# Node loop of a tree feed-forward layer: batches of eight pairs, rounds of 32, weight transfers issued 3, 3 and 2 by three engines

**Profile.** One profiled execution on the slowest core, in us unless ns is written; L12 is line 12 of the kernel. 1 busy time (PEld: TensorE's weight loads), 2 busy tenths in 40 slices (PEclk: granted clock), 3 DMA queues, 4 the chain that ended last, 5 costly groups with the idle time before them and its releaser, 6 DMA issues. The chain is left out here.

```text
span 3993.2 us, 54272 instructions
## 1 busy us (share of the span) xinstructions
PE 3093.4 (77%) x16522; PEld 2324.2 (58%) x16523; DVE 1978.7 (50%) x7508; ACT 1443.0 (36%) x4365; POOL 2085.0 (52%) x2268
## 2 busy tenths in 40 slices
PE   8799478387699677786787887787787787778777
PEld 3343254246455366676676676676676676666666
DVE  6655322557223455454545545545545555554543
ACT  0265130010023144443444444444344444344443
POOL 0000110203200277777777777777777777777774
PEclk9899789569899889889988888889888988898889
DMA  4220133015441333333333333333333333333332
GB/s 151 85 94 32 32 115 129 19 46 165 136 160 46 120 106 105 106 106 105 105 107 105 106 106 106 106 106 106 105 105 106 105 105 107 106 105 105 105 106 72
DMA packets 198369, 403.38 MB, mean 101 GB/s; under 512 B 43707, under 2 KB 92867, under 8 KB 195524
## 3 DMA queue, kind: packets, MB, share of 16 engines
q0 software_dynamic: 103424, 279.19, 23.9%
q1 hardware_dynamic: 80836, 114.47, 8.6%
q10 hardware_dynamic: 13824, 6.30, 0.6%
HBM read 392.84 MB, written 6.95 MB: 100 GB/s over the span
## 5 line engine op out<-in xcount | busy, mean ns | idle before, releaser
L1801 POOL DMA_INDIRECT table_rows<-in_tables,row_i x2048 | 1950.3, 952 | 639.9 <-issue 617.7
L1832 PE MATMUL psum<-pick_diag,table_rows 128*128 128x128 f32 x4096 | 840.9, 289 | 80.2 <-DMA table_rows<-in_tables,row_i 79.8
L1834 PE MATMUL psum<-table_rows,pick_diag 128*128 128x128 f32 x4096 | 831.5, 286 | 0.0
L1832 PEld LDWEIGHTS psum<-pick_diag,table_rows 128*128 128x128 f32 x4096 | 666.2, 205 | 90.6 <-DMA table_rows<-in_tables,row_i 90.4
L1834 PEld LDWEIGHTS psum<-table_rows,pick_diag 128*128 128x128 f32 x4096 | 662.2, 203 | 0.0
L1914 ACT ACTIVATE pick_diag<-ident,w 128x128 f32<-128x128 f32 x2064 | 630.4, 390 | 0.0
L1855 PE MATMUL psum<-ring,kv 128*128 128x128 f32 x2238 | 418.8, 365 | 221.1 <-ACT ring L1923 221.1
L1855 PEld LDWEIGHTS psum<-ring,kv 128*128 128x128 f32 x2238 | 388.6, 271 | 255.9 <-ACT ring L1923 255.9
L2053 DVE TENSOR_TENSOR r<-r 128x1 f32<-128x1 f32 x123 | 20.0, 162 | 852.3 <-PE psum L1858 852.3
L1820 PE MATMUL psum<-kv,ring 128*128 128x512 f32 (+3 forms) x648 | 284.9, 573 | 93.0 <-ACT kv L1908 82.2
L1850 PE MATMUL psum<-ident,ring 128*128 128x128 f32 x1119 | 167.8, 287 | 155.7 <-ACT ring L1923 153.9
(11 more groups left out here) (515 smaller groups left out, 4575.5 us busy)
## 6 DMA issues: line engine op xcount, KB each, us to landing
ring<-in_adjT SPq DMA_DIRECT2D x80, 1024.0 KB, 5.1
table_rows<-in_tables,row_i POOLq DMA_INDIRECT x2048, 2.7
node_w<-in_fff_w SPq DMA_DIRECT2D x192, 64.0 KB, 2.0
node_w<-in_fff_w ACTq DMA_DIRECT2D x96, 64.0 KB, 1.9
node_w<-in_fff_w POOLq DMA_DIRECT2D x96, 64.0 KB, 2.2
ew<-in_moe_w SPq DMA_DIRECT2D x8, 514.0 KB, 3.9
l_ew<-in_l_ew SPq DMA_DIRECT2D x1, 1536.0 KB
h_scat<-zero SPq DMA_DIRECT2D x1, 1280.0 KB, 6.0
```

Of the source, the lines that this page charges most:

```text
L1801: pool.indirect_dma_start(rows[:, t % SLOTS, k, :], None, io["tables"], bass.IndirectOffsetOnAxis(ap=row_i[:, t % (2 * SLOTS), k:k + 1], a ...
L1832: pe.matmul(bank[4][:, 2 * KEYS:2 * KEYS + P], rows[:, slot, k, 0:P], diag[:, c % 2, k, :], start=(k == 0), stop=(k == TOP - 1))
L1834: ins = pe.matmul(bank[4][:, 2 * KEYS + P:2 * KEYS + 2 * P], diag[:, c % 2, k, :], rows[:, slot, k, P:2 * P], start=False, stop=(k == TOP ...
```

**Old kernel.**

| | value |
|---|---|
| time, median of 3 | 3986.42 us |
| time of the profiled execution | 3994.8 us |
| its span | 3993.2 us |
| TensorE busy | 3093.4 us (77%) |
| VectorE busy | 1978.7 us (50%) |
| GpSimd busy | 2085.0 us (52%) |
| the node loop, first transfer issued to last pair's matmul begun | 873.7 to 1028.9 us |
| weight transfers in the loop | 384 of 64 KB; issue to landing 1.7 to 2.7 us, median 2.1 |

**Reference program.**

```python
def _L1_ffn_ref(x, w1s, b1s, w2s, b2s):
    ...
    for _ in range(DEPTH + 1):                      # DEPTH = 7
        all_nodes.append(current)
        score = jnp.einsum('td,td->t', flat_x, w1s[current]) + b1s[current]
        all_logits.append(score)
        choice = ((jnp.sign(score) + 1.0) / 2.0).astype(jnp.int32)
        current = current * 2 + choice + 1
    logits = jnp.stack(all_logits, axis=1)
    path_weights = jax.nn.gelu(jnp.abs(logits), approximate=False)
    out = jnp.zeros((T, OUTPUT_WIDTH), dtype=x.dtype)
    for i in range(DEPTH + 1):
        nodes_i = all_nodes[i]
        t_i = jnp.einsum('td,tdo->to', flat_x, w2s[nodes_i]) + b2s[nodes_i]
        out = out + t_i * path_weights[:, i][:, None]
    return out.reshape(B, S, OUTPUT_WIDTH)
```

**Change tried.** A batch has eight pairs in place of four and a round has 32 in place of 16; there are still four batches in a round, hence four batches in flight. The weights of a round lie in the first two slots of `ring` (16 KB per partition, 32 tiles of 128x128) in place of a tensor of their own. SyncE now issues three transfers of each batch, ScalarE three and GpSimd two. The counts that TensorE waits for follow.

```diff
-                PB, WR = 4, 16
+                PB, WR = 8, 32
                 assert NP % WR == 0
                 BATCHES = WR // PB
-                wt = sb("node_w", [P, WR, P], scope=s3)
+                wt = ring[:, 0:2, :].rearrange("p s (k d) -> p (s k) d", d=P)
                 picked = sb("picked_tok", [P, WR, P], scope=s3)
...
                 @block.sync
                 def _(sp):
-                    fetch(sp, mybir.EngineType.SP, (0, 1), w_in)
+                    fetch(sp, mybir.EngineType.SP, (0, 1, 2), w_in)
 
                 @block.scalar
                 def _(act):
-                    fetch(act, mybir.EngineType.Activation, (2,), w_in)
+                    fetch(act, mybir.EngineType.Activation, (3, 4, 5), w_in)
 
                 @block.gpsimd
                 def _(pool):
-                    fetch(pool, mybir.EngineType.Pool, (3,), pool_w_in)
+                    fetch(pool, mybir.EngineType.Pool, (6, 7), pool_w_in)
...
                             o = batch(col_o, mybir.EngineType.PE, r, b, N - P)
-                            pe.wait_ge(w_in[b], r * 48 + 48)
-                            pe.wait_ge(pool_w_in[b], r * 16 + 16)
+                            pe.wait_ge(w_in[b], r * 96 + 96)
+                            pe.wait_ge(pool_w_in[b], r * 32 + 32)
```

**Predicted.** The prediction took SyncE's issuing to pace the node loop before and VectorE after: 48 batches at about 2.7 us, 130 us, plus 2 make 132 against 155, so 3986 - 23 = 3963 us, range 3953 to 3977.

**After the run.** New time over old: 0.996, so close to no change.

The changed kernel took 3974.0 us, the median of nine runs (3965.1 to 3983.36), beside 3990.33 us for the kernel before (nine runs, 3984.43 to 4004.99): a ratio of 0.996, 95% interval 0.9944 to 0.9975. Measured once more it took 3974.54 against 3996.18 us, a ratio of 0.9946 (0.9933 to 0.996). So the change saves about 16 us by the first measurement and 22 by the second; the intervals overlap.

What follows compares the result with a forecast made beforehand.

Steps and rivals of the forecast that it cites:

- SyncE as the pacer before: Node loop before: SyncE's issuing sets the pace, 1.53 us a batch, 147 us for 96 batches, nearly the whole loop.
- SyncE's batch of eight: Changed node loop: SyncE needs 2.04 us a batch, or 2.55 if the overhead grows with the values loaded.
- VectorE as the pacer after: Changed node loop: VectorE becomes the pacer at 2.58 us a batch, or 2.88 if its gap doubles; about 2.7 expected.
- The transfers as a limit: Node loop, slower end: transfers limit at 147 GB/s, 3.57 us a batch, loop 171 us, kernel 4002 us; chance of slower 0.03.
- The weights in the ring: Weights' new place in the ring costs nothing, as the ring is refilled only behind the barrier after the loop.
- The sum: Whole kernel: 3986 less 23 us gives 3963 us, all of the saving on the path.
- the loop's term: Node loop: 130 us plus about 2 for first fill and last batch, 132 against 155, 23 us saved.

**Why the prediction was right, and what it misjudged.**

**The main cause.** The change takes 21 us off the node loop because two engines' streams of instructions, and neither the transfers nor the arithmetic, paced it: SyncE's before the change and VectorE's after it. Before, each weight transfer cost SyncE 0.52 us and each batch of four another 0.5 us, most of it the load of four table values into registers (0.30 us). With two transfers that made 1.53 us a batch, 6.4 us a round of four batches with the round's end, and 155.3 us for the loop. With batches of four kept and the transfers evened out over SyncE and ScalarE the loop took 145.3 us, 10.0 less, and VectorE paced (kernel 3987.7 beside 3998.0 us). With batches of eight and the old shares of SyncE, ScalarE and GpSimd it took 143.7 us, 11.6 less, and SyncE still paced. With both it took 134.1 and, again, 134.2 us. So each part alone gives about half, for a reason of its own: the split takes SyncE out of the way, and the larger batch lowers the cost of a pair on both engines. That VectorE's stream is what then paces was shown by taking its register work away at full pick width: the loop fell from 134.1 to 119.3 us.

**SyncE as the pacer before: right.** The prediction read this from its starts, 1.53 us apart even while buffers were free. Its 96 batches at 1.53 us gave 147 us; the other 8 are mostly the round's end, about 0.25 us on each of 24 rounds, which was left out. The evened-out split showed the pacer, as the waits of TensorE for weights fell from 41.1 to 3.6 us with the same transfers. The Trainium skill's page "DMA: Bandwidth & Descriptors", section "Rules for kernel authors", states that spreading DMAs over SyncE, ScalarE and GpSimd brings no bandwidth and saves only the sequencer's issue time. The trace agrees on what is saved; here that issue time was the limit, so the bandwidth rose as well, from 164 GB/s to 177 with the split alone (stretch 902 to 954 us).

**SyncE's batch of eight: between the two bounds given.** For three transfers and the overhead of a batch I gave 2.04 us if the overhead were fixed and 2.55 if it doubled; it was 2.28 where nothing held SyncE. The load of values on SyncE took 299 ns for four and 524 for eight.

**VectorE as the pacer after: right in size, wrong in what it stands for.** I took its batch of eight as busy time of the picks (2 x 1.14 us) and a gap (0.30 us), 2.58 us and at most 2.88, and went on with 2.7; it was 2.63 within a round and 2.76 with the round's end, for a loop of 134.1 us against my 132. But the busy time is not what limits it. With picks of half the width VectorE's batch stayed at 2.64 us and the loop at 134.1; with picks of full width and no register work the loop fell to 119.3. VectorE's instruction stream paces: a load of eight values (0.60 us), and for each pick register operations. An estimate: at half width the picks of a batch start 0.24 us apart, as their register operations do; eight of these are 1.9 us, and the load with what stands around it makes up the rest of 2.63. That the sum came out was in part luck. The picks of a batch took 2.19 us and not 2.28, the gap 0.45 us and not 0.30, and the two errors nearly cancel; and the picks at full width happen to take not much less than the stream's 2.63 us. The same sum gives the wrong price for narrower picks: I expected 116 us for the run at half width and it took 134.1.

**The transfers as a limit: rightly held unlikely.** I named a fall to 147 GB/s as the way to a slower end. The loop moved 193 to 197 GB/s, where the forecast wanted 194, and the median time from issue to landing went only from 2.1 to 2.3 us. The longest went from 2.7 to 4.8 us, and a single issue by SyncE took up to 1.40 us where 0.33 is usual, but VectorE's rounds after the first stayed at 11.05 to 11.07 us.

**The weights in the ring: right.** Laying the weights in the ring and changing nothing else gave a ratio of 1.0007 and a loop of 155.3 us.

**The sum: the loop's term was 2 us too large, and the rest is no larger than the scatter.** I forecast 23 us less; the loop gave 21.2. The kernel's time fell by 16 us in the first measurement and 22 in the second. I took the kernel before at 3986 us, the median of three runs; nine gave 3990. Those 4 us and the 7 us between 23 and 16 make the difference between 3963 and 3974 us. Of the 7 us, 2 are the loop's term. The other 5 stand within the first measurement's own interval, which reaches from 10 to 22 us saved, and the second measurement saved 22; where they arose was not found. The profiled execution of the first measurement lost 7.4 us outside of the loop, in stages with the same instructions, and a second one of the same kernel did not; but at 3980.96 us it lay 7 us above the median, so its loss does not explain the median. I put a chance of 0.6 on faster by over 0.5%; the first measurement says 0.4% and the second 0.54%, so the outcome lies on that border, and 0.6 was somewhat too sure.

**What to carry to other kernels.**

Where an engine does small dynamic work in a loop, time its instruction stream and not only its busy share: starts at an even spacing while nothing holds it mean that it is the pacer, though it shows as idle or as "issue". Such a loop is helped by evening out the issue over engines and by larger batches, and each only until the next engine's stream takes over, so work out the cost of a batch for every engine before choosing a split. To tell an engine's data from its instructions, halve the data: if the batch keeps its length, the gap grows and the gap is no wait for another engine, the instructions are the limit, and taking register work away is what helps (here 14.8 us of 134.1).

**What the runs showed of the hardware.**

A load of table values into registers grows nearly with their number: 299 ns for four and 524 for eight on SyncE, 344 and 598 on VectorE. A pick with addresses from registers costs VectorE's queue two kinds of register instructions; their rows in the changed kernel (min, median, max ns) are

```profile
L1422 DVEq FUSED_REGOPS  x384: 87/93/117, 880.5 to 1012.2; - x192
L1422 DVE SCALAR_TENSOR_TENSOR picked_tok<-node,nrel,scaled x384: 342/346/353, 880.7 to 1012.4; 128x128 f32 x192
L1422 DVEq ALU_OP  x336: 40/40/52, 880.9 to 1012.3; - x168
```

where one dynamic address costs TensorE a register operation of 37 ns, and SyncE one of 37 and a MOVE of 29 ns. Halving a pick's width shortened a pick only from 346 to 284 ns, and the spacing of the picks in a batch from 0.26 to 0.24 us. The second spacing is not the price of 64 columns: the register operations of successive picks start 0.24 us apart in both kernels, and at half width each pick starts right behind its own. At full width the picks fall behind them a little more with each pick, and the load for the next batch begins before the last pick has.
